# A graph network's scatter-adds without a bound on their index

## The chip, the cores and the metric

The kernel runs on one core of a Trainium2 chip. The time is the device time of one execution in microseconds (us). The kernel before took 2120.45 us, the median of three runs from 2118.93 to 2120.46 us.

## The reference

Two message passing layers run over a graph of 50,000 nodes and 25,000 edges, with 96 features a node. Cut to what matters here:

```python
h = relu(layernorm(x))                                 # layer 0
msg = relu(h[src] + edge_attr_96 @ W_edge.T + b_edge)
aggr = segment_sum(msg, dst, 50000)                    # a scatter-add by dst
x = x + mlp((1 + eps) * h + aggr)
h = relu(layernorm(x))                                 # layer 1
message = mlp_bn(concat[h[src], h[dst], edge_feat])
x = x + segment_sum(message, dst, 50000) + mlp_bn(h)   # a second scatter-add by dst
```

`mlp_bn` is a matrix product, a relu and a normalization over all edges (or all nodes). In both layers rows are gathered by the edges' indices, and messages are added to the rows of an array in HBM by `dst`.

## The kernel before, in words

The work has four stages, one after the other, each a block with a program for every engine:

- **Edge stage of layer 0** (`edge_phase_0`, tiles named `e_...`, lines 186 to 527). The 25,000 edges are cut into 49 groups of 4 tiles of 128 edges.
- **Node stage** (`node_phase`, tiles `n_...`): 98 groups of 512 nodes.
- **Edge stage of layer 1** (`edge_phase_1`, tiles `e_...` too, lines 755 to 1188): again 49 groups of 4 tiles. In the free time of TensorE, ScalarE and VectorE the same steps carry a part of the nodes' work: four node groups a step in the "u" part (the first half of the steps), five a step in the "y" part (from step 28).
- **Final stage** (`final_phase`, tiles `f_...`): the sum over all nodes.

An edge stage is a software pipeline: at step t, each engine works on groups of different age (`t.live(n)`, `t.group(n)`: the group that came in n steps ago). Semaphores link the engines.

GpSimd (POOL) only issues the indirect transfers there. Each moves 128 rows, one for each index in a column of an index tile: a gather from HBM to SBUF (line 323 in layer 0, line 900 in layer 1), or a scatter from SBUF to HBM that adds to the rows it meets (`compute_op=ALU.add`, lines 337 and 912). Per step:

- layer 0: twice (2 scatters of the group that came in 6 steps ago, 2 gathers of the new group);
- layer 1: twice (4 gathers, for source and destination, then 2 scatters of the group that came in 4 steps ago).

An index may occur in several tiles, so a pair of scatters waits until the pair before has landed (`wait_ge(scattered[u], pairs_landed(...))`); the indices of one scatter, and of the two of one pair, differ, since equal destinations within 256 edges are summed beforehand by a matrix product with a 0/1 matrix `S` (`e_same_dst`, made by VectorE in lines 412 and 1009). The others that wait for scatters are VectorE ahead of its copy of the scatter's indices (lines 421 and 1021) and ScalarE ahead of its copy of the sums to `tot` (lines 487 and 1069): both buffers have two slots. TensorE's product of layer 0 (line 506) waits for ScalarE's normalized rows `e_h` (line 471). The first scatter of layer 0 waits for 36 transfers of zeros to the array.

Each scatter carries `bounds_check=P * TILES - 1` (50303, the array's last row) and `oob_is_err=True`. The gathers carry neither. All indices lie within the array: edges from padding and repeated destinations go to its spare rows.

Of the kernel before, what the change touches and what calls it, by code (L numbers as in the profile page):

```python
# [33 lines left out]
ALU = mybir.AluOpType  # L34
# [3 lines left out]
P = 128  # L38
# [8 lines left out]
TILES = NT + 1  # L47
# [14 lines left out]
def done(g):  # L62

    return g + 1 + START
# [121 lines left out]
def edge_phase_0(nc, d, k):  # L186
    with Phase(nc, "e0") as ph:
# [8 lines left out]
        tot = ph.sb("tot", [P, 2, G, C])  # L196
# [33 lines left out]
        xs_in, scattered = ph.sems("xs_in", 4), ph.sems("scattered")  # L230
# [17 lines left out]
        with nc.Block() as block:  # L248
# [51 lines left out]
            @block.gpsimd  # L300
            def _(pool):
                ph.prime(pool)
                pool.memset(zero[:, :], 0.0).then_inc(zero_made, 1)
                pool.memset(k.ident[:, :], 0.0).then_inc(masks_filled, 1)
                pool.memset(first[:, :, :], 1.0).then_inc(masks_filled, 1)
                pool.wait_ge(masks_filled, 2)
                pool.affine_select(out=k.ident[:, :], in_=k.ident[:, :], compare_op=ALU.not_equal, fill=1.0,
                                   base=0, pattern=[[-1, P]], channel_multiplier=1).then_inc(masks_made, 1)

                for u in range(2):  # L310
                    pool.affine_select(out=first[:, u, :], in_=first[:, u, :], compare_op=ALU.is_gt, fill=0.0,
                                       base=u * P, pattern=[[-1, 2 * P]], channel_multiplier=1).then_inc(masks_made, 1)

                for u in range(2):
                    pool.iota(dumpi[:, u:G:2], pattern=[[0, G // 2]], base=DUMP + u, channel_multiplier=TILES).then_inc(masks_made, 1)

                def gather(t, j):
                    s = t.slot(0, 4)
                    if j == 0:
                        pool.wait_ge(gidx_made, done(t.group(0)))  # L320
                        pool.wait_ge(h_made, ago(t.group(0), 4))
                        settle_waits(pool, k.pool_mark)
                    pool.indirect_dma_start(out=xs[:, s, j, :], out_offset=None, in_=xrows,  # L323
                                            in_offset=bass.IndirectOffsetOnAxis(ap=gidx[:, s, j:j + 1], axis=0)).then_inc(xs_in[s], 16)

                def scatter(t, j):
                    g = t.group(6)
                    if j == 0:
                        pool.wait_ge(tot_out, done(g))
                        pool.wait_ge(sidx_made, done(g))  # L330
                        if not t.again(6, 1):
                            pool.wait_ge(agg0_zeroed, 16 * ZN)
                    if j == 2 or j == 0 and t.again(6, 1):
                        for u in range(2):
                            pool.wait_ge(scattered[u], pairs_landed(g, j // 2))
                        settle_waits(pool, k.pool_mark)
                    pool.indirect_dma_start(out=aggrows, out_offset=bass.IndirectOffsetOnAxis(ap=sidx[:, t.slot(6), j:j + 1], axis=0),  # L337
                                            in_=tot[:, t.slot(6), j, :], in_offset=None, compute_op=ALU.add,
                                            bounds_check=P * TILES - 1, oob_is_err=True).then_inc(scattered[j % 2], 16)

                def step(t):
                    for half in range(2):
                        if t.live(6):
                            for j in (2 * half, 2 * half + 1):
                                scatter(t, j)
                        if t.live(0):
                            for j in (2 * half, 2 * half + 1):
                                gather(t, j)

                steps(pool, step)  # L350
                for u in range(2):
                    pool.wait_ge(scattered[u], pairs_landed(EG))
# [402 lines left out]
def edge_phase_1(nc, d, k):  # L755
    with Phase(nc, "e1") as ph:
# [9 lines left out]
        tot = ph.sb("tot", [P, 2, G, C1])  # L766
# [84 lines left out]
        with nc.Block() as block:  # L851
# [32 lines left out]
            @block.gpsimd  # L884
            def _(pool):
                ph.prime(pool)
                pool.memset(msg[:, :, :, C:C1], 1.0).then_inc(ones_made, 1)
                pool.memset(nothing[:, :], 0.0).then_inc(nothing_made, 1)
                for v in range(4):
                    pool.sem_inc(uT_out[v], 16)  # L890

                def gather(t, j):
                    g, s = t.group(0), t.slot(0, 4)
                    if j == 0:
                        pool.wait_ge(gidx_made, done(g))
                        pool.wait_ge(s_made, ago(g, 4))
                        pool.wait_ge(d_made, ago(g, 4))
                        settle_waits(pool, k.pool_mark)
                    for v, (to, got) in enumerate(((hs, hs_in), (hd, hd_in))):
                        pool.indirect_dma_start(out=to[:, s, j, :], out_offset=None, in_=hrows,  # L900
                                                in_offset=bass.IndirectOffsetOnAxis(ap=gidx[:, s, v, j:j + 1], axis=0)).then_inc(got[s], 16)

                def scatter(t, j):
                    g = t.group(4)
                    if j == 0:
                        pool.wait_ge(tot_out, done(g))
                        pool.wait_ge(sidx_made, done(g))
                    if j == 2 or j == 0 and t.again(4, 1):
                        for u in range(2):
                            pool.wait_ge(scattered[u], pairs_landed(g, j // 2))  # L910
                        settle_waits(pool, k.pool_mark)
                    pool.indirect_dma_start(out=aggrows, out_offset=bass.IndirectOffsetOnAxis(ap=sidx[:, t.slot(4), j:j + 1], axis=0),  # L912
                                            in_=tot[:, t.slot(4), j, :], in_offset=None, compute_op=ALU.add,
                                            bounds_check=P * TILES - 1, oob_is_err=True).then_inc(scattered[j % 2], 16)

                def step(t):
                    for half in range(2):
                        if t.live(0):
                            for j in (2 * half, 2 * half + 1):
                                gather(t, j)  # L920
                        if t.live(4):
                            for j in (2 * half, 2 * half + 1):
                                scatter(t, j)

                steps(pool, step)
                for u in range(2):
                    pool.wait_ge(scattered[u], pairs_landed(EG))
# [478 lines left out]
```

## Time and profile before

| | |
|---|---|
| time, median of 3 runs | 2120.45 us |
| span of the profiled execution | 2116.0 us |
| time around that span, by the median | 4.45 us |
| busy: POOL | 1558.5 us (74%) |
| busy: TensorE matmul (PE) | 1425.8 us (67%) |
| busy: VectorE (DVE) | 1092.8 us (52%) |
| busy: ScalarE (ACT) | 677.6 us (32%) |
| mean granted TensorE clock | 0.863 |

For the profiled execution the profile gives its span alone, from its first to its last instruction; 4.45 us is the median time less this span. Busy times are sums over the four stages, which are limited by different engines, so a share of the span says little by itself. POOL's busy time in an indirect transfer is the time in which it writes the transfer's descriptors; the transfer itself runs afterwards on the 16 DMA engines.

### The profile page before, as it was taken

The numbers are of one execution on the slowest core, as the hardware profiler recorded it, in microseconds if no ns is written. First come the engines' busy times: TensorE is split into PE (matmuls) and PEld (weight loads), VectorE is DVE, ScalarE is ACT, GpSimd is POOL, SyncE is SP. The second block draws the span as 40 slices with busy tenths as digits, with TensorE's granted clock in tenths as the row PEclk, the third lists the DMA queues.
The fourth block names the chain that finished last, engine by engine and source line by source line (L and its number), as shares of the span: only waits on it lengthen the run. The fifth ranks groups of instructions, "written<-read, shape, count | busy, mean of one in ns | idle before, by whom it ended". The sixth has DMA issues, their size and how long they took to land. (4 is left out here: it accounts for less than half of the span.)

```text
span 2116.0 us, 33357 instructions
## 1 busy us (share of the span) xinstructions
PE 1425.8 (67%) x7262; PEld 1095.0 (52%) x7262; DVE 1092.8 (52%) x4111; ACT 677.6 (32%) x1671; POOL 1558.5 (74%) x1387
## 2 busy tenths in 40 slices
PE   2867776666666088888698888788698889861000
PEld 1655555555555055555366665556687778851000
DVE  3555555555554199999654444333222222211999
ACT  1222222222221077878533222222111111111665
POOL 4488888888886487777477777777777777774666
PEclk9999999999999999999799888987678866775555
DMA  8744444444443255556356555554445544423776
GB/s 319 225 92 94 92 95 94 94 94 93 89 94 51 47 190 198 192 195 199 129 167 174 138 121 140 145 131 97 88 101 115 109 94 100 97 36 57 238 235 215
DMA packets 195307, 278.90 MB, mean 132 GB/s; under 512 B 81798, under 2 KB 119686, under 8 KB 195246
## 3 DMA queue, kind: packets, MB, share of 16 engines
q1 hardware_dynamic: 119982, 229.88, 34.1%
q0 software_dynamic: 75264, 48.33, 18.2%
q8 instruction: 24, 0.39, 0.1%
q14 instruction: 37, 0.30, 0.0%
HBM read 162.03 MB, written 116.05 MB: 131 GB/s over the span
## 5 line engine op out<-in xcount | busy, mean ns | idle before, releaser
L337 POOL DMA_INDIRECT agg<-e_tot,e_scatter_idx x196 | 316.0, 1612 | 109.8 <-issue 56.8
L912 POOL DMA_INDIRECT agg<-e_tot,e_scatter_idx x196 | 313.4, 1599 | 79.9 <-issue 66.1
L323 POOL DMA_INDIRECT e_xs<-in_x,e_gather_idx x196 | 219.7, 1121 | 75.0 <-issue 59.3
L506 PE MATMUL e_ps_pre<-layer_w_e,e_eaT 97*128 97x96 f32 x392 | 129.2, 433 | 203.8 <-ACT e_h L471 177.9
L900 POOL DMA_INDIRECT e_h_src<-h,e_gather_idx x196 | 195.2, 996 | 60.5 <-issue 53.5
L900 POOL DMA_INDIRECT e_h_dst<-h,e_gather_idx x196 | 190.4, 972 | 59.7 <-issue 53.9
L506 PEld LDWEIGHTS e_ps_pre<-layer_w_e,e_eaT 97*128 97x128 f32 x392 | 104.9, 328 | 217.7 <-ACT e_h L471 164.8
L523 PEld LDWEIGHTS e_ps_tot<-e_msg,e_same_dst 128*128 128x128 f32 x784 | 171.0, 330 | 76.2 <-issue 71.6
L523 PE MATMUL e_ps_tot<-e_msg,e_same_dst 128*128 128x96 f32 x784 | 182.5, 427 | 4.4 <-DVE e_same_dst L412 4.4
L737 PEld LDWEIGHTS n_ps_w<-layer_w,n_r1T 97*128 97x128 f32 x784 | 95.5, 191 | 132.7 <-ACT n_r1T L655 115.7
L1021 DVE COPY e_scatter_idx<-all_scatter_row 128x4 int32 (+1 forms) x49 | 8.8, 180 | 299.6 <-DMA agg<-e_tot,e_scatter_idx 294.9
L421 DVE COPY e_scatter_idx<-all_scatter_row 128x4 int32 (+1 forms) x49 | 8.3, 170 | 292.5 <-DMA agg<-e_tot,e_scatter_idx 292.5
L1122 PE MATMUL e_ps_node<-e_w_out,e_node_in 97*128 97x96 f32 x784 | 130.9, 327 | 38.7 <-DVE all_x L965 38.7
L1112 PE MATMUL e_ps_node<-e_h1T,all_w_node 96*96 96x512 f32 x196 | 122.5, 711 | 48.8 <-ACT e_uT L1045 48.0
L1240 POOL TENSOR_TENSOR f_y<-f_y,f_agg 128x384 f32<-128x384 f32 x98 | 108.8, 1110 | 62.8 <-DVE f_agg L1284 42.6
L1122 PEld LDWEIGHTS e_ps_node<-e_w_out,e_node_in 97*128 97x128 f32 x784 | 120.3, 237 | 66.6 <-issue 35.4
L1069 ACT COPY e_tot<-e_ps_tot 128x388 f32<-128x388 f32 x49 | 23.6, 482 | 401.0 <-DMA agg<-e_tot,e_scatter_idx 400.2
L737 PE MATMUL n_ps_w<-layer_w,n_r1T 97*128 97x96 f32 x784 | 110.2, 283 | 51.8 <-ACT n_r1T L655 51.8
L615 POOL TENSOR_TENSOR n_agg<-n_h,n_agg 128x384 f32<-128x384 f32 x98 | 98.2, 1002 | 59.4 <-DVE n_h L711 58.4
L480 ACT ACTIVATE e_std<-e_var,all_ln_eps 128x12 f32<-128x12 f32 x49 | 14.9, 303 | 378.5 <-DVE e_var L432 378.5
L949 DVE COPY e_h1T<-e_ps_node 96x512 f32<-96x512 f32 x98 | 66.9, 683 | 127.2 <-PE e_ps_node L1104 127.1
L1302 ACT ACTIVATE f_y<-f_shift_row,f_agg 128x96 f32<-128x96 f32 x392 | 109.1, 361 | 52.0 <-DMA f_agg<-agg 49.0
(148 smaller groups left out, 3619.7 us busy)
## 6 DMA issues: line engine op xcount, KB each, us to landing
e_dst_row<-in_dst_row SPq DMA_DIRECT2D x98, 256.0 KB, 3.2
agg<-n_zero SPq DMA_DIRECT2D x49, 388.0 KB, 3.0
f_agg<-agg SPq DMA_DIRECT2D x49, 388.0 KB, 3.4
agg<-e_zero SPq DMA_DIRECT2D x36, 524.0 KB, 8.4
all_x<-in_x SPq DMA_DIRECT2D x49, 384.0 KB, 3.4
n_agg<-agg SPq DMA_DIRECT2D x98, 192.0 KB, 2.5
h<-n_h SPq DMA_DIRECT2D x98, 192.0 KB, 1.9
e_node_in<-h SPq DMA_DIRECT2D x98, 192.0 KB, 3.9
```

What stands on the lines that cost most here:

```text
L323: pool.indirect_dma_start(out=xs[:, s, j, :], out_offset=None, in_=xrows, in_offset=bass.IndirectOffsetOnAxis(ap=gidx[:, s, j:j + 1], axis ...
L337: pool.indirect_dma_start(out=aggrows, out_offset=bass.IndirectOffsetOnAxis(ap=sidx[:, t.slot(6), j:j + 1], axis=0), in_=tot[:, t.slot(6), ...
L506: T.matmul(ps_pre[s][:, j, :], eaT[:, s, j * P:(j + 1) * P], k.w_e0[:, :], start=True, stop=False)
L523: last = T.matmul(ps_tot[s][:, j, :], S[:, s, i, (j % 2) * P:(j % 2 + 1) * P], msg[:, s, i, :], start=(u == 0), stop=(u == 1))
L615: pool.tensor_tensor(agg[:, s, :, :], h0[:, t.slot(2), :, :], agg[:, s, :, :], ALU.add).then_inc(hh_made, 1)
L737: last = T.matmul(ps_2[s][:, j, :], r1T[:, s, j * P:(j + 1) * P], k.w2[:, :], start=True, stop=True)
L900: pool.indirect_dma_start(out=to[:, s, j, :], out_offset=None, in_=hrows, in_offset=bass.IndirectOffsetOnAxis(ap=gidx[:, s, v, j:j + 1], a ...
L912: pool.indirect_dma_start(out=aggrows, out_offset=bass.IndirectOffsetOnAxis(ap=sidx[:, t.slot(4), j:j + 1], axis=0), in_=tot[:, t.slot(4), ...
L1112: T.matmul(ps_u, k.w_node[:, :], h1T[:, v % 2, :], start=True, stop=True).then_inc(u_made, 1)
L1122: last = T.matmul(ps_n[y_slot(t, 0, v, 2)][:, j * C:(j + 1) * C], node_in[0:C1, s, j * P:(j + 1) * P], w_out[:, :], start=True, stop=True)
L1240: pool.tensor_tensor(y[:, s, :, :], y[:, s, :, :], agg[:, s, :, 0:C], ALU.add).then_inc(sum_made, 1)
L1302: last = A.activation(y[:, s, j, :], c_row[:, :], ACT.Copy, scale=agg[:, s, j, C:C1])
```

## The change

The bound goes from both scatters; nothing else is edited. What is added, and to which rows, stays. Each engine's instructions stand in the same order before and after, but for the register move that brought the bound ahead of each scatter, which is no longer there (POOLq MOVE at lines 337 and 912). After the change the gathers and the scatters are both without a bound; what still differs between them is the direction and the addition.

```diff
@@ -335,8 +335,7 @@
                     pool.indirect_dma_start(out=aggrows, out_offset=bass.IndirectOffsetOnAxis(ap=sidx[:, t.slot(6), j:j + 1], axis=0),
-                                            in_=tot[:, t.slot(6), j, :], in_offset=None, compute_op=ALU.add,
-                                            bounds_check=P * TILES - 1, oob_is_err=True).then_inc(scattered[j % 2], 16)
+                                            in_=tot[:, t.slot(6), j, :], in_offset=None, compute_op=ALU.add).then_inc(scattered[j % 2], 16)
@@ -910,8 +909,7 @@
                     pool.indirect_dma_start(out=aggrows, out_offset=bass.IndirectOffsetOnAxis(ap=sidx[:, t.slot(4), j:j + 1], axis=0),
-                                            in_=tot[:, t.slot(4), j, :], in_offset=None, compute_op=ALU.add,
-                                            bounds_check=P * TILES - 1, oob_is_err=True).then_inc(scattered[j % 2], 16)
+                                            in_=tot[:, t.slot(4), j, :], in_offset=None, compute_op=ALU.add).then_inc(scattered[j % 2], 16)
```

## Rows read from the trace of the kernel before

**Rows 1.** The page's 40 slices, 53 us each: busy tenths, and the clock.
```profile
PE   2867776666666088888698888788698889861000
POOL 4488888888886487777477777777777777774666
PEclk9999999999999999999799888987678866775555
```

**Rows 2.** Groups by line, POOL: line, operation, count, busy us, mean ns, idle, releasers.
```profile
L337 POOL DMA_INDIRECT agg<-e_tot,e_scatter_idx x196 | 316.0, 1612 | 109.8 <-issue 56.8 <-DMA agg<-e_zero 23.4 <-DMA agg<-e_tot,e_scatter_idx 16.0
L912 POOL DMA_INDIRECT agg<-e_tot,e_scatter_idx x196 | 313.4, 1599 | 79.9 <-issue 66.1 <-ACT e_tot L1069 8.8 <-DMA agg<-e_tot,e_scatter_idx 5.0
L323 POOL DMA_INDIRECT e_xs<-in_x,e_gather_idx x196 | 219.7, 1121 | 75.0 <-issue 59.3 <-DMA agg<-e_tot,e_scatter_idx 13.1 <-DVE e_gather_idx L383 2.6
L900 POOL DMA_INDIRECT e_h_src<-h,e_gather_idx x196 | 195.2, 996 | 60.5 <-issue 53.5 <-DMA agg<-e_tot,e_scatter_idx 7.0
```

**Rows 3.** Line 337: ns min/median/max, first and last start; time from start to landing.
```profile
L337 POOLq MOVE  x196: 29/29/29, 73.7 to 722.6; - x196
L337 POOL DMA_INDIRECT agg<-e_tot,e_scatter_idx x196: 1552/1594/2233, 74.6 to 724.7; - x196
...
DMA to landing us min/median/max: 3.1/3.3/5.0
```

**Rows 4.** Line 323, the gather of layer 0, the same view.
```profile
L323 POOL DMA_INDIRECT e_xs<-in_x,e_gather_idx x196: 940/1026/1807, 8.3 to 653.0; - x196
...
DMA to landing us min/median/max: 2.4/2.6/7.6
```

**Rows 5.** Timeline, layer 0, all engines: start us, length us, engine, what, idle before.
```profile
402.57 1.76 POOL L323 DMA_INDIRECT e_xs<-in_x,e_gather_idx  x1 [0.30 <-DMA agg<-e_tot,e_scatter_idx]
402.62 1.12 DVE L412 TENSOR_SCALAR e_same_dst<-e_dst_row,all_dst_f 128x256 f32<-128x256 int32 x4
...
404.63 1.62 POOL L337 DMA_INDIRECT agg<-e_tot,e_scatter_idx  x1 [0.30 <-issue]
406.56 1.58 POOL L337 DMA_INDIRECT agg<-e_tot,e_scatter_idx  x1 [0.30 <-issue]
408.44 1.03 POOL L323 DMA_INDIRECT e_xs<-in_x,e_gather_idx  x1 [0.30 <-issue]
409.77 0.98 POOL L323 DMA_INDIRECT e_xs<-in_x,e_gather_idx  x1 [0.30 <-issue]
411.05 1.62 POOL L337 DMA_INDIRECT agg<-e_tot,e_scatter_idx  x1 [0.30 <-issue]
...
418.02 1.62 POOL L337 DMA_INDIRECT agg<-e_tot,e_scatter_idx  x1 [0.30 <-issue]
```

**Rows 6.** Timeline, POOL, the end of layer 0's scatters.
```profile
698.48 1.55 POOL L337 DMA_INDIRECT agg<-e_tot,e_scatter_idx  x1 [2.51 <-DMA agg<-e_tot,e_scatter_idx]
700.34 1.55 POOL L337 DMA_INDIRECT agg<-e_tot,e_scatter_idx  x1 [0.30 <-issue]
704.60 1.55 POOL L337 DMA_INDIRECT agg<-e_tot,e_scatter_idx  x1 [2.71 <-ACT e_tot L487]
```

**Rows 7.** Timeline, layer 1: two scatters that are one step apart, DVE beside one.
```profile
1313.86 1.70 POOL L912 DMA_INDIRECT agg<-e_tot,e_scatter_idx  x1 [0.30 <-issue]
1314.34 1.13 DVE L1009 TENSOR_SCALAR e_same_dst<-e_dst_row,all_dst_f 128x256 f32<-128x256 int32 x4
...
1331.77 1.62 POOL L912 DMA_INDIRECT agg<-e_tot,e_scatter_idx  x1 [0.30 <-issue]
```

**Rows 8.** Waits between 300 and 600 us: who waited for whom, total us, times, longest.
```profile
DVE e_scatter_idx L421 <- DMA agg<-e_tot,e_scatter_idx: 137.8, 23, 6.3
PEld e_ps_pre L506 <- ACT e_h L471: 97.5, 22, 5.1
PE e_ps_pre L506 <- ACT e_h L471: 92.2, 22, 4.8
```

**Rows 9.** Stretches of 100 or 36 us: PE, PEld, DVE, ACT, POOL busy (instructions), clock, DMA.
```profile
400.00:500.00 100.00, 68.54 (x253) 54.75 (x254) 52.95 (x292) 24.23 (x61) 82.03 (x60) 1.00 0.47 93
...
1116.00:1152.00 36.00, 33.55 (x220) 24.24 (x219) 19.48 (x42) 13.28 (x22) 28.68 (x25) 1.00 0.64 165
...
1224.00:1260.00 36.00, 28.69 (x145) 19.54 (x145) 11.94 (x26) 9.47 (x16) 28.69 (x25) 0.80 0.57 134
...
1728.00:1764.00 36.00, 33.46 (x159) 29.34 (x158) 8.73 (x24) 4.38 (x8) 28.68 (x25) 0.58 0.43 86
...
1800.00:1836.00 36.00, 34.35 (x240) 32.09 (x239) 9.42 (x26) 4.38 (x8) 28.52 (x25) 0.83 0.52 114
```

**Rows 10.** Waits between 1060 and 2000 us.
```profile
ACT e_tot L1069 <- DMA agg<-e_tot,e_scatter_idx: 400.2, 45, 16.3
```

## The prediction

> **What bounds the kernel now.** I began with the slices of the page. In the two edge stages (slices 3 to 13 and 21 to 36) POOL stands at 7 or 8 tenths all the way, and no other engine is as even [rows 1]. The view of groups by line says what POOL does there: 392 scatters, 629 us, and 588 gathers; and what stands ahead of each instruction is nearly always "issue", that is, no wait that the profile knows [rows 2]. The timeline shows it instruction by instruction: each one begins 0.30 us after the one before, and that 0.30 is there ahead of every instruction alike. A step of layer 0 runs from the scatter at 404.63 to that at 418.02, 13.39 us, which is four scatters (1.62 or 1.58), four gathers and eight gaps of 0.30 [rows 5]. A step of layer 1 is 1331.77 - 1313.86 = 17.91 us with eight gathers [rows 7]. So POOL's instruction stream is the clock of both edge stages. The stretches agree: POOL is busy for 82.03 of 100 us in layer 0 and 28.7 of 36 in layer 1, and the rest is those gaps [rows 9].
>
> The waits say the same from the other side. VectorE (137.8 us in 300) and ScalarE (400.2 us in layer 1) stand still until a scatter has landed, so they are ahead of POOL, not behind it [rows 8, 10]. TensorE's wait for `e_h` in layer 0, 92.2 us in 22 steps, is VectorE's wait handed on: its row comes after that stop in program order [rows 8]. The node stage and the final stage issue no scatter, and the change does not touch them.
>
> **The change part by part.** The first part is the register move ahead of each scatter, 29 ns in POOL's queue [rows 3]. It costs nothing today: the gap is 0.30 us ahead of a gather, which has no move, and 0.30 ahead of a scatter [rows 5]. Its removal gives zero; if it did show, 392 x 0.029 = 11 us would be all.
>
> The second part is the scatter's own time on POOL. The trace has no scatter without a bound, so I bound it from both sides. Upper end: nothing changes, 1.61 us in layer 0 and 1.60 in layer 1 [rows 2]. Lower end: it becomes as short as a gather, which takes 128 indices too and has no bound: median 1.026 us in layer 0, at least 0.940 [rows 4]. I see no reason why it should be shorter than a gather; for the range I let it reach 1.00. The gap of about 0.6 us between the two kinds is the bound, the addition, the direction, or a mixture. The nearest row is the gather's. I take 1.12, the gathers' mean in layer 0 [rows 2], a tenth above their median, as room for what the addition keeps. That choice carries the whole forecast.
>
> The Trainium skill says something on this split: by "DMA: Bandwidth & Descriptors", Anatomy of one DMA, generating descriptors is a small and variable part, and many can be written before the extra ones show. If an addition needed more descriptors than a gather, they would by that rule be cheap, and the 0.6 us would be the bound's; the sum would be the one for a scatter of 1.00 us, below. No row before the change can show that.
>
> Sum, if POOL stays the limit: layer 0, 196 x (1.612 - 1.12) = 96 us; layer 1, 196 x (1.599 - 1.12) = 94 us; together 190 us. The scatters at the end of a stage, without gathers between, count too: there a pair waits 2.51 to 2.71 us after the last one's descriptors are written [rows 6]. I take the landing to follow the end of the writing: start to landing is 3.3 us for a scatter of 1.59 and 2.6 for a gather of 1.03, so 1.7 and 1.6 us after the end [rows 3, 4]. A shorter scatter then moves the next pair forward by its whole saving.
>
> What is late next? First, the wait for the pair before. It has 2.91 us between the end of a pair and the start of the next (0.30 + 1.03 + 0.30 + 0.98 + 0.30) and needs about 2.51 [rows 5, 6]. The saving lies before that stretch, not in it, so the slack of 0.4 us stays. In layer 1 four gathers lie there. Second, TensorE in layer 0: 68.54 us busy in 100, at the full clock [rows 9], is 9.2 us a step against a new step of 13.39 - 4 x 0.49 = 11.4 us. It fits, and its wait shrinks from 4.2 us a step (92.2 / 22) to about 2. VectorE, 53% busy, fits. Third, TensorE in layer 1, where the new step is 17.91 - 4 x 0.48 = 16.0 us, 10.7% shorter, or 3.9 us in a stretch of 36. Most stretches have room (28.69 busy at 1224). Three of those that I looked at have little: 2.45 us idle at 1116, 2.54 at 1728, 1.65 at 1800 [rows 9]. Their shortfalls are 1.5 + 1.4 + 2.3 = 5 us, and I take 10 with the start of the stage, where four steps of gathers come in at once. Against this, the stretch at 1728 was at 0.58 of the clock, thus mostly at 1.2 GHz, and did 159 matmuls, while that at 1116, at 2.4 GHz throughout, did 220 in the same busy time. TensorE is not short of capacity, it lacks clock, and the waits that come from POOL are the ones that get shorter. Last, the first dozen scatters of layer 0, which start while the zeroing has held everything up: I take off 4 us.
>
> So 190 - 10 - 4 = 176 us. The profiled execution's span is 2116.0 us, which gives 1940; with the 4.45 us by which the median of the runs lies above that span, 1944 us. I forecast **1945 us**. With the scatter at 1.00 the sum is 196 x 0.612 + 196 x 0.599 = 237, less 25 since TensorE takes more back, which gives 1908; with the scatter at 1.25 it is 71 + 68 = 139, less 8, which gives 1989. The forecast's own range is 1905 to 1990.
>
> **The rivals.**
>
> *The bound costs nothing*, and the addition is what makes a scatter longer than a gather. For it: the add is a real difference, which the gathers don't have, and the move is hidden. Against it: nothing in the rows. Then the time stays at 2120 us.
>
> *The gap is shared.* The scatter ends between 1.25 and 1.58 us, at 1.40 say: 196 x 0.212 + 196 x 0.199 = 81 us, nearly all of it kept, 2042 us.
>
> *TensorE becomes the limit of layer 1.* The four stretches of layer 1 have 2.45, 7.31, 2.54 and 1.65 us idle of 36, 3.5 on average [rows 9]. If all were like this mean, the clock stayed and half of the idle time stayed too, a stretch would give back 1.75 us rather than 3.9: 42 of the 94 us, so 2120 - 92 - 42 = 1986 us. Against it: the wait of 400.2 us that ScalarE has for scatters [rows 10].
>
> *Slower: VectorE gets in POOL's way.* Where the four `e_same_dst` instructions start as a gather starts, the gather takes 1.76 us rather than 1.03, 0.73 more [rows 5]. In layer 1 they fall 0.48 us after a scatter's start and cost it some 0.1 us [rows 7]. With other lengths POOL's instructions stand elsewhere. If in every step of layer 1 a start met them, it would cost 49 x 0.6 = 30 us beyond today's. A step saves 4 times what a scatter does, so this decides only if a scatter saves less than 0.6 / 4 = 0.15 us; at 0.03 us (12 us in all) the time would be 2120 + 30 - 12 = 2138 us. The Trainium skill has the rule in "SBUF — State Buffer", two separate sides: while VectorE holds the port pair that it shares with GpSimd, GpSimd can't write descriptors. By that rule, the 1.76 us row agrees; that of 1.70 agrees in small.
>
> **How the numbers follow.** Chances: forecast 0.42; TensorE limits layer 1 0.06; shared gap 0.20; no change 0.22; slower 0.10. A measurement of this kernel can tell about 0.2%, 4 us, from no change. Faster is 0.42 + 0.06 + 0.20 = 0.68, the same 0.22, slower 0.10. The range must reach to the case of no change, since its chance alone is over 0.2: 1908 to 2124 us, which leaves out slower and a little below.
>
> **What the changed profile would show.** The group of the scatters is where it is decided: near 1.1 us, the forecast; 1.6, no change; between, the shared gap. No move stands at those lines. A step between equal scatters is 11.4 us in layer 0 and 16.0 in layer 1, with gaps still of 0.30 us; if those before a pair grow, the landing does not follow the writing and my third step is wrong. TensorE's wait for `e_h` falls to about 2 us a step. In layer 1 ScalarE still waits for scatters; if instead POOL waits for `e_tot`, TensorE is the limit. The gathers' means stay near 1.12 us in layer 0 and 1.00 in layer 1; if those of layer 1 rise, VectorE is in the way. The node stage and the final stage keep their lengths. What would make the prediction wrong is above all the share of the bound in that 0.6 us, which no row of the kernel before separates.

## The result: faster by 1.6%, and none of it in the scatters

The changed kernel takes 2087.03 us (median of 4 runs, 2085.45 to 2089.31), the kernel before 2120.45 us beside it (2118.93 to 2120.87). The ratio is 0.984, with a 95% interval from 0.982 to 0.986: 33 us less, where the prediction had 176.

The groups by line, on the page of the kernel after (line, operation, count, busy us, mean ns, idle before), to be held against [rows 2]:

```profile
L337 POOL DMA_INDIRECT agg<-e_tot,e_scatter_idx x196 | 313.8, 1601 | 110.8 <-issue 58.8
L911 POOL DMA_INDIRECT agg<-e_tot,e_scatter_idx x196 | 315.0, 1607 | 81.9 <-issue 56.4
L323 POOL DMA_INDIRECT e_xs<-in_x,e_gather_idx x196 | 223.5, 1140 | 74.9 <-issue 58.9
```

The scatters of layer 0 went from 1612 to 1601 ns, those of layer 1 from 1599 to 1607: nothing. A step of layer 0 in the timeline of after, POOL alone (start us, length us), the counterpart of [rows 5]:

```profile
407.56 1.62 POOL L337 DMA_INDIRECT agg<-e_tot,e_scatter_idx  x1 [0.30 <-issue]
409.49 1.58 POOL L337 DMA_INDIRECT agg<-e_tot,e_scatter_idx  x1 [0.30 <-issue]
411.37 1.02 POOL L323 DMA_INDIRECT e_xs<-in_x,e_gather_idx  x1 [0.30 <-issue]
412.70 0.97 POOL L323 DMA_INDIRECT e_xs<-in_x,e_gather_idx  x1 [0.30 <-issue]
```

The lengths and the gaps are the same. The register moves are gone, and the gap of 0.30 us in which they stood stays. So where are the 33 us? The starts of the stages tell. Timeline of before, POOL, the first instruction of the node stage:

```profile
731.59 0.74 POOL L601 MEMSET n_zero<- 128x776 f32 x1 [5.32 <-issue]
```

and of after:

```profile
733.78 0.74 POOL L600 MEMSET n_zero<- 128x776 f32 x1 [5.24 <-issue]
```

Layer 1 begins with its first gather, which the view of the gathers' line gives as the first start: 1043.0 us before, and in after

```profile
L899 POOL DMA_INDIRECT e_h_src<-h,e_gather_idx x196: 940/953/1532, 1013.6 to 1857.2; - x196
```

Layer 0 is 2.2 us longer, the node stage 31.6 us shorter (1043.0 - 731.6 = 311.4; 1013.6 - 733.8 = 279.8), and from there to the end it is 1073.0 us before and 1073.2 after (spans 2116.0 and 2086.8). The whole gain lies in the stage that the change does not edit. In the page's slices it shows too (slices 15 to 19; compare [rows 1]):

```profile
PE   2876666677666179999598888878698889961000
POOL 4488888888886579998577877777777777764666
```

Here is one step of the node stage before, VectorE and POOL out of the timeline of all engines:

```profile
881.63 1.00 POOL L615 TENSOR_TENSOR n_agg<-n_h,n_agg 128x384 f32<-128x384 f32 x1 [0.61 <-DVE n_h L711]
...
882.90 0.83 POOL L620 TENSOR_TENSOR n_h<-all_x,layer_mean 128x384 f32 x1 [0.27 <-POOL n_agg L615]
883.09 0.65 DVE L701 SCALAR_TENSOR_TENSOR n_nbias<-n_mean_var,n_rstd 128x4 f32<-128x4 f32 x1
...
883.66 0.43 DVE L706 TENSOR_SCALAR n_h<-n_h,n_rstd 128x96 f32<-128x96 f32 x1
...
884.01 0.55 DVE L711 SCALAR_TENSOR_TENSOR n_h<-n_h,layer_rstd 128x384 f32<-128x384 f32 x1
...
884.74 1.00 POOL L615 TENSOR_TENSOR n_agg<-n_h,n_agg 128x384 f32<-128x384 f32 x1 [0.71 <-DVE n_h L711]
```

and one after (the same instructions, a line or so higher in the file):

```profile
880.75 1.00 POOL L614 TENSOR_TENSOR n_agg<-n_h,n_agg 128x384 f32<-128x384 f32 x1
...
881.34 0.43 DVE L700 SCALAR_TENSOR_TENSOR n_nbias<-n_mean_var,n_rstd 128x4 f32<-128x4 f32 x1
...
881.69 0.26 DVE L705 TENSOR_SCALAR n_h<-n_h,n_rstd 128x96 f32<-128x96 f32 x1
881.87 0.55 DVE L710 SCALAR_TENSOR_TENSOR n_h<-n_h,layer_rstd 128x384 f32<-128x384 f32 x1
...
882.01 1.09 POOL L619 TENSOR_TENSOR n_h<-all_x,layer_mean 128x384 f32 x1 [0.27 <-POOL n_agg L614]
...
883.36 1.00 POOL L614 TENSOR_TENSOR n_agg<-n_h,n_agg 128x384 f32<-128x384 f32 x1
```

Read the ends. Before, VectorE's bias (128x4, tiny) starts 0.19 us behind POOL's subtraction and ends at 883.74, just when the subtraction ends (883.73). After, it starts in POOL's add, ends with it (881.77 and 881.75), and `n_h` starts 0.14 us ahead of the subtraction; now it is the subtraction that is held, 1.09 us rather than 0.83. Each makes the other wait. The Trainium skill has the rule, in "SBUF — State Buffer" on the two sides: the port pair shared by VectorE and GpSimd is locked, not split; the bias's ends, which fall together with POOL's within 0.02 us, agree. The subtraction agrees too: here it ends 0.68 us behind the end of `n_h` (883.10 and 882.42), and again 0.68 us behind it where it took 1.25 us, in the rows at 779.75 below.

So the node loop has two cycles. In the slow one POOL waits for `n_h`: 1.00 (add) + 0.27 + 0.83 (subtraction) + 1.01 (product, `n_h`, handover) = 3.11 us. In the fast one POOL waits for none of VectorE's results: 1.00 (add) + 0.27 + 1.05 (subtraction, to the start of the next operation) + 0.30 (a third, short operation of POOL, on 128x96, up to the next add) = 2.62 us. POOL is then the limit. In the slow cycle that third operation falls in the time in which POOL waits for `n_h`. Groups by line between 760 and 1000 us, before:

```profile
L701 DVE SCALAR_TENSOR_TENSOR n_nbias<-n_mean_var,n_rstd 128x4 f32<-128x4 f32 x79 | 52.3, 662 | 0.0
L706 DVE TENSOR_SCALAR n_h<-n_h,n_rstd 128x96 f32<-128x96 f32 x79 | 33.8, 428 | 0.0
...
L615 POOL TENSOR_TENSOR n_agg<-n_h,n_agg 128x384 f32<-128x384 f32 x80 | 80.0, 1000 | 51.1 <-DVE n_h L711 51.1
```

and after:

```profile
L700 DVE SCALAR_TENSOR_TENSOR n_nbias<-n_mean_var,n_rstd 128x4 f32<-128x4 f32 x91 | 38.0, 418 | 0.0
L705 DVE TENSOR_SCALAR n_h<-n_h,n_rstd 128x96 f32<-128x96 f32 x91 | 24.6, 270 | 0.0
...
L614 POOL TENSOR_TENSOR n_agg<-n_h,n_agg 128x384 f32<-128x384 f32 x88 | 87.8, 998 | 5.2 <-DVE n_h L710 5.2
```

In 240 us there were 80 steps before and 88 after; the wait for `n_h` fell from 51.1 to 5.2 us.

Worked out from the starts of POOL's add, the intervals between two steps are (12th to 20th of the 97, us):

| kernel | intervals 12 to 20 | then |
|---|---|---|
| before | 2.82 2.82 2.91 2.96 **3.11** 3.01 3.00 3.01 3.11 | 3.03 on average |
| after | 2.82 2.83 2.91 2.96 **3.43** 2.79 2.62 2.62 2.62 | 2.62 |

Both go the same way up to the 15th. At the 16th, in the third step of the node loop's first pass, after has one long interval, and is fast from then on: about 77 intervals x 0.41 = 31.6 us. The rows of after at that place:

```profile
775.05 1.01 POOL L614 TENSOR_TENSOR n_agg<-n_h,n_agg 128x384 f32<-128x384 f32 x1 [0.61 <-DVE n_h L710]
776.32 0.83 POOL L619 TENSOR_TENSOR n_h<-all_x,layer_mean 128x384 f32 x1 [0.27 <-POOL n_agg L614]
...
778.48 1.00 POOL L614 TENSOR_TENSOR n_agg<-n_h,n_agg 128x384 f32<-128x384 f32 x1 [1.02 <-DVE n_h L710]
779.75 1.25 POOL L619 TENSOR_TENSOR n_h<-all_x,layer_mean 128x384 f32 x1 [0.27 <-POOL n_agg L614]
```

VectorE, over the same place:

```profile
777.44 0.55 DVE L710 SCALAR_TENSOR_TENSOR n_h<-n_h,layer_rstd 128x384 f32<-128x384 f32 x1
...
779.77 0.55 DVE L710 SCALAR_TENSOR_TENSOR n_h<-n_h,layer_rstd 128x384 f32<-128x384 f32 x1
```

`n_h` had ended at 777.99. In the slow cycle's other steps the add follows such an end by 0.1 to 0.2 us, and here by 0.49. The "1.02 <-DVE n_h" puts the whole wait down to VectorE, and 0.3 to 0.4 us of it are not VectorE's. They are not the transfer's either that the add also waits for: it was issued at 772.29, and such a transfer lands 2.5 to 3.0 us after its issue there. I call this time the hold. Behind it the subtraction (779.75) no longer stands clearly ahead of the next `n_h` (779.77): it starts 0.02 us ahead and is still the one that is held, 1.25 us. The experiments ask three things: what a scatter's time is made of, whether the hold is what turns the cycle, and what the hold hangs on.

### The profile page after: what moved, and what is told of

The parts are those of the page before. It is cut to its first block and busy times, and to the rows that moved or that the text cites. A ratio compares the mean times of both kernels' runs of the same rounds, so it can differ in the third digit from the quotient of the medians.

```text
span 2086.8 us, 32965 instructions
## 1 busy us (share of the span) xinstructions
PE 1436.2 (69%) x7262; PEld 1103.9 (53%) x7262; DVE 1060.9 (51%) x4111; ACT 678.4 (33%) x1671; POOL 1577.2 (76%) x1387
## 3 DMA queue, kind: packets, MB, share of 16 engines
q0 software_dynamic: 75264, 48.33, 19.2%
## 5 line engine op out<-in xcount | busy, mean ns | idle before, releaser
L337 POOL DMA_INDIRECT agg<-e_tot,e_scatter_idx x196 | 313.8, 1601 | 110.8 <-issue 58.8
L911 POOL DMA_INDIRECT agg<-e_tot,e_scatter_idx x196 | 315.0, 1607 | 81.9 <-issue 56.4
L323 POOL DMA_INDIRECT e_xs<-in_x,e_gather_idx x196 | 223.5, 1140 | 74.9 <-issue 58.9
L522 PEld LDWEIGHTS e_ps_tot<-e_msg,e_same_dst 128*128 128x128 f32 x784 | 171.0, 330 | 75.6 <-issue 71.7
L1092 PEld LDWEIGHTS e_ps_tot<-e_msg,e_same_dst 128*128 128x128 f32 x784 | 120.8, 233 | 11.9 <-issue 11.9
L1092 PE MATMUL e_ps_tot<-e_msg,e_same_dst 128*128 128x97 f32 x784 | 125.4, 314 | 0.0
```

The source lines that it names most:

```text
L522: last = T.matmul(ps_tot[s][:, j, :], S[:, s, i, (j % 2) * P:(j % 2 + 1) * P], msg[:, s, i, :], start=(u == 0), stop=(u == 1))
L1092: last = T.matmul(ps_tot[:, j, :], S[:, s, i, (j % 2) * P:(j % 2 + 1) * P], msg[:, s, i, :], start=(u == 0), stop=(u == 1))
```

## The experiments

### One layer at a time

`l0_only` drops the bound at line 337 alone, `l1_only` at line 912 alone.

```diff
-    in_=tot[...], in_offset=None, compute_op=ALU.add,
-    bounds_check=P * TILES - 1, oob_is_err=True)
+    in_=tot[...], in_offset=None, compute_op=ALU.add)
```

> The bound is dropped in layer 0's scatters only. The changed kernel left the scatters at 1.60 us and the edge stages at 13.4 and 17.9 us a step; its gain of some 33 us stands in the node stage, where a step went from 3.03 to 2.62 us. Theory A (the moves that are gone from POOL's program ahead of the node stage shift where POOL is held up once at the start of the node loop, and that flips the order in which POOL and VectorE meet): this kernel has the same program up to and through the node stage as the changed one, so a node step is 2.62 us and the time about 2087. Theory B (the bound-less scatters of layer 1, or the whole of both, give the gain in their own stages): half of it, about 2104. Theory C (the node stage's mode hangs on anything in the program): undetermined.

Measured: 2084.42 us, ratio 0.983 (0.981 to 0.985): all of the gain. The scatters are unchanged; the 16th interval is 3.42 and 2.62 follows.

> The bound is dropped in layer 1's scatters only. Theory A: the program up to the end of the node stage is that of the kernel before, so a node step stays at 3.03 us and the time at 2120. Theory B: about 2104. If the scatter of layer 1 itself gained anything, the time falls below 2120 by 196 times that.

Measured: 2117.83 us, ratio 1.000 (0.998 to 1.001): nothing. Intervals of 3.03 us, no hold. What works is thus in the program ahead of the node stage, and reaches into it.

### The moves put back

`moves`, on the kernel after:

```diff
+    bound = pool.alloc_register("bound0")
...
+    pool.reg_mov(bound, P * TILES - 1)      # ahead of each scatter, layer 1 alike
     pool.indirect_dma_start(...)
```

> The changed kernel (no bound) with a register move of the same constant put back ahead of each scatter, so that POOL's program has the length that it had before. Theory A in its narrow form (length of POOL's program decides): node step 3.03 us, time 2120. Rival (the bound itself decides, in the instruction or in when the last scatter of layer 0 lands): node step 2.62 us, time 2087.

Measured: 2088.06 us, ratio 0.984 (0.981 to 0.987). The expectation was missed, since the kernel was not the one meant: the page counts 32965 instructions, as many as for the kernel after, so no move was issued (nothing reads the registers). The run says nothing of the moves.

### The fast order written into the kernel before

`phase_before`: the bounds stay, and POOL's subtraction waits for VectorE's bias of the same step.

```diff
     pool.wait_ge(hh_made, ago(g, 2))
+    if t.live(10):
+        pool.wait_ge(nb_made, done(t.group(10)))
     pool.tensor_tensor(h0[:, s, :, :], ...)
```

> The kernel before, bounds and all, with one wait more in the node stage: POOL starts its subtraction for h0 only after VectorE has made the n_nbias of the same step. Theory (two modes: in the slow one POOL's h0 starts just ahead of VectorE's n_nbias, which then takes 0.65 us instead of 0.42 and n_h's scaling 0.43 instead of 0.26, after which POOL waits 0.6 for VectorE): the wait makes the fast order hold in every step, so a node step is about 2.6 us and the time 2085 to 2090 though the bounds are there. Rival (the order is only a sign of something else, such as the transfers): the step stays at 3.03, or grows by the wait.

Measured: 2083.79 us, ratio 0.984 (0.981 to 0.986), intervals of 2.62 us from the 11th on. Bounds on every scatter, and the whole gain. In its timeline the subtraction waits 0.35 us for the bias and then needs 1.00 rather than 1.09:

```profile
880.06 1.00 POOL L615 TENSOR_TENSOR n_agg<-n_h,n_agg 128x384 f32<-128x384 f32 x1
881.42 1.00 POOL L622 TENSOR_TENSOR n_h<-all_x,layer_mean 128x384 f32 x1 [0.35 <-DVE n_nbias L703]
```

`phase_after` is the kernel after with the same wait.

> The changed kernel with one wait more: POOL's h0 subtraction waits until VectorE's bias of the same step is done, so the fast order is written into the program. Theory (the order of VectorE and POOL in a node step is all that the change won): the same time as the changed kernel, 2084 to 2088 us, since it is in the fast cycle already; node intervals 2.62 us, from about the 11th on. If the change won anything besides (a cheaper scatter, say), this kernel would beat the kernel before with the same wait (2083.8 us) by as much; by the theory the two agree within 4 us. Rival (the wait costs POOL time where the cycle is fast already): over 2092 us.

Measured: 2087.57 us, ratio to before 0.984 (0.981 to 0.987). With the order fixed, bound and no bound (2083.79, 2082.05 to 2088.59; and 2087.57, 2080.65 to 2091.94) can't be told apart: to within the some 5 us that these intervals leave, the order is all that the change won.

### The length of POOL's program ahead of the node stage

Layer 0's bounds put one move ahead of each scatter that is written in POOL's program, 52 places ahead of the node loop (the first and last steps are written out, the middle is a loop of four). Without them the node loop stands 52 instructions earlier. The next four kernels move it with increments of a semaphore that nobody waits for, after layer 0's last scatter:

```diff
+    for _ in range(52):                     # 76 or 20 in the others
+        pool.sem_inc(k.pool_mark, 1)
```

> The changed kernel with 52 semaphore increments (64 bytes of program each, 17 ns each) on POOL after the last scatter of layer 0, while it is in flight. 52 is the number of moves that the change took out of POOL's program ahead of the node stage, so that stage's code lies where it lay before. Nobody waits for the semaphore. Theory A (where the node loop's code lies decides whether POOL is held up by 0.4 us in the loop's first pass, and that flips the order): no hold, node step 3.03 us, time about 2120 without any bound. Rival (the bounds on the scatters themselves decide): step 2.62, time 2087.

> The kernel before, bounds and all, with 76 such increments at the same place: 76 = 128 - 52, so that the node loop's code lies where it lies in the changed kernel, but for a whole 8 KB. If program is fetched in pieces of 8 KB (37 fetches of 0.30 MB in all before), the node loop is cut at the same instruction as in the changed kernel: POOL is held up once in the loop's first pass, node step 2.62 us, time about 2087 though all bounds are there. Rival (position matters in another way, or the bound itself): step 3.03, time 2120.

> The kernel before with 20 such increments at the same place. Theory A: by the place where the changed kernel is held up, the cut still lies outside the node loop (it moves to 6 instructions behind the loop's end), so no hold, step 3.03 us and 2120. Rival (any disturbance of POOL ahead of the node stage flips it): step 2.62, time 2087.

> The changed kernel with 20 increments of a mark on POOL after layer 0's last scatter: a program 20 instructions longer up to the node loop, where 52 brought the slow cycle back and where the changed kernel's hold stood about 24 instructions into the loop's body. Theory (the hold is tied to a place in the program's length): it moves some 20 instructions towards the loop's start, from the third step of its first pass to the first, so a long interval at the 14th rather than the 16th, or none. If it still stands in the loop and turns the cycle: 2.62 us afterwards and 2087 us; if it comes too early to turn it, as the memset at the step ahead of the loop did: 3.01 us and 2120 us. Rival (the hold is not tied to the length, but goes with the missing bounds): 3.43 us at the 16th interval and 2087 us as before.

| kernel | bounds | loop's place against after | 16th interval | then | us | ratio (95%) |
|---|---|---|---|---|---|---|
| after | no | 0 | 3.43 | 2.62 | 2087.03 | 0.984 (0.982 to 0.986) |
| `after_n20` | no | +20 | 3.11 | 3.03 | 2119.55 | 0.998 (0.997 to 1.000) |
| `after_n52` | no | +52 | 3.12 | 3.03 | 2115.51 | 0.999 (0.998 to 1.000) |
| before | yes | +52 | 3.11 | 3.03 | 2120.45 | 1 |
| `before_n20` | yes | +72 | 3.11 | 3.03 | 2120.54 | 1.002 (1.000 to 1.004) |
| `before_n76` | yes | +128 | 3.40 | 2.62 | 2092.27 | 0.989 (0.986 to 0.991) |

Each ratio is against the kernel before run beside it, whose median was between 2117.80 and 2120.64 us. Twenty idle instructions take the whole gain away from the changed kernel, and 76 give most of it to the kernel before (25.5 us against the 2117.80 beside it; the rest I did not take apart). The hold is there at 0 and at +128, at the same step, and not at 20, 52 and 72. `gather_bound`, below, has 52 moves more than the kernel before ahead of the loop and stands at +104: 3.10 at the 16th, and then 3.03.

This fits program code that is fetched in pieces of 128 instructions. The page has two instruction queues, one with packets of 16 KB (q8) and one with packets of 8 KB (q14: 37 packets, 0.30 MB before). In the second, one packet moves with the length, by the view of its packets in short windows. The kernel after has none from 776.2 to 779.2 us and two from 779.2 to 779.5 (the held add starts at 778.48). At 0 and at +128 there are two such packets 0.8 to 1.2 us behind the start of the 17th add, and at the other lengths a single one near there. The other packet is earlier in them: 6.2 us ahead of that add at +20, about 21 us at +52, some 35 us at +72, 46 us at +104. The longer the program, the earlier it comes, until 128 brings it back. So POOL's program does come in pieces of that length. What the hold itself is stays open: it lies ahead of the packet, no packet of this queue falls in it, and at 20, 52, 72 and 104 the packet comes without a long interval.

### A late POOL instruction made by hand

If the hold is the cause and not a companion, a delay of another kind must do the same. On the kernel before, a memset of an unused tile on POOL ahead of the add, once, in the last step ahead of the loop:

```diff
+    if t.count is not None and t.group(0) == 15:
+        pool.memset(idle[:, :], 0.0)        # 128x400; then 128x700, 950, 1200
     pool.tensor_tensor(agg[:, s, :, :], ...)
```

> The kernel before, bounds and all, with one memset of an unused 128x400 tile on POOL ahead of its n_agg add of the node loop's group 15, once in the whole program: a single delay of about 0.4 us. Theory (the node loop has two cycles, and one late POOL instruction at the right place throws it from the slow one to the fast one for good): the intervals between POOL's n_agg adds are near 3.4 us once and 2.62 us afterwards rather than 3.03, the node stage is about 31 us shorter, and the time about 2087 us. Rival (length or position of POOL's program decides, not a delay): 2120 us and 3.03 us an interval. If the delay falls where it does not flip the order: 2121 us.

Measured: 2120.71 us, ratio 1.000 (0.999 to 1.002). The 13th interval is 3.19, then 2.82, 2.96, 3.10, 3.01. The order turned for that step only: the bias took 0.14 us, the product 0.84.

> The kernel before with one memset on POOL, once, at the place of the run with 128x400 elements, but 128x700 long: about 0.7 us of delay instead of the 0.4 that turned the order of one step only. Theory (a single late POOL instruction throws the node loop into the fast cycle, if it is late enough to let VectorE's bias, product and n_h start first): VectorE's bias takes 0.14 us at that step and stays short, the intervals between POOL's n_agg adds are one of 3.4 to 3.6 us and then 2.62, and the time is about 2088 us. Rival (the cycle can't be turned by a single delay, and the hold seen in the fast runs is only a companion of another cause): intervals of 3.0 us again and 2120 us.

Measured: 2123.14 us, ratio 1.000 (0.999 to 1.002); 3.44, 2.49, 2.96, 3.10. Bias and product were short, `n_h` took 1.19 us. Timeline of this kernel, VectorE (POOL's subtraction started at 772.36):

```profile
772.12 0.18 DVE L704 SCALAR_TENSOR_TENSOR n_nbias<-n_mean_var,n_rstd 128x4 f32<-128x4 f32 x1
772.23 0.26 DVE L709 TENSOR_SCALAR n_h<-n_h,n_rstd 128x96 f32<-128x96 f32 x1
772.40 1.19 DVE L714 SCALAR_TENSOR_TENSOR n_h<-n_h,layer_rstd 128x384 f32<-128x384 f32 x1
```

> As the runs with a memset of 128x400 and of 128x700 elements at the same place, now of 128x950, about 0.9 us. With 700 VectorE's bias and product came first, but its n_h (start 772.40) began 0.04 us after POOL's subtraction (772.36) and took 1.19 us rather than 0.55, and the step fell back. Theory (a single delay suffices once all three of VectorE's instructions are ahead): POOL's subtraction starts near 772.6, n_h takes 0.55, intervals of 2.62 us follow for good, time about 2088 us. Rival (no single delay can turn it from this place, the last step ahead of the loop, where POOL's gap between add and subtraction is 0.08 us and not 0.27): 3.01 us again and 2121 us.

> As the runs with a memset of 400, 700 and 950 ahead of the n_agg add in the last step ahead of the loop, now 128x1200, about 1.1 us, once in the program. With 950 POOL's subtraction began at 771.11 and VectorE's n_h at 771.15, again 0.04 us too late. Theory (whoever starts first keeps the other out, and the order lasts): subtraction near 771.35 behind n_h, one interval near 3.9 us, and then 2.62 us for good: 2088 us. Rival (what is turned at the last step ahead of the loop falls back, since the gap ahead of the subtraction grows from 0.08 to 0.22 and 0.27 us there): 3.01 us and 2121 us.

Measured: 2119.91 (ratio 0.999, 0.998 to 1.001) and 2119.83 us (0.999, 0.998 to 1.001). In all three of the longer ones `n_h` starts 0.04 us behind the subtraction. That is no accident, and makes it likely that no length would do at this step, against what I had expected of the last one. Timeline of the kernel with 128x1200, POOL:

```profile
771.49 1.00 POOL L618 TENSOR_TENSOR n_agg<-n_h,n_agg 128x384 f32<-128x384 f32 x1
772.57 0.83 POOL L623 TENSOR_TENSOR n_h<-all_x,layer_mean 128x384 f32<-128x384 f32 x1
```

and VectorE:

```profile
771.91 0.59 DVE L704 SCALAR_TENSOR_TENSOR n_nbias<-n_mean_var,n_rstd 128x4 f32<-128x4 f32 x1
772.43 0.26 DVE L709 TENSOR_SCALAR n_h<-n_h,n_rstd 128x96 f32<-128x96 f32 x1
772.61 1.20 DVE L714 SCALAR_TENSOR_TENSOR n_h<-n_h,layer_rstd 128x384 f32<-128x384 f32 x1
```

The bias is held until the add ends (772.49), so `n_h` follows that end by 0.12 us, whatever the delay. The subtraction follows it by 0.08, 0.04 us ahead of `n_h`, and wins. In the loop's steps POOL's gap there is 0.27 us, and `n_h` can win. None of the four lengths kept the fast order ahead of the loop; in the loop the kernel after keeps it. So I put the memset there, between add and subtraction in the third of the eight steps of the loop's body:

```diff
     pool.tensor_tensor(agg[:, s, :, :], ...)
+    if t.count is None and t.pos == 2:
+        pool.memset(idle[:, :], 0.0)        # 128x400; then 128x900
```

> The kernel before with a memset of an unused 128x400 tile on POOL between the n_agg add and the h0 subtraction, in the third of the eight steps of the node loop's body, thus at the step at which the changed kernel has its hold, and again every eighth step. Theory (a POOL delay of 0.4 us at that step throws the loop into the fast cycle): from the 16th interval on VectorE's bias takes 0.14 to 0.27 us in most steps, the intervals are 2.62 us but for one of up to 3.0 in each eight; the time is 2087 us plus at most 10 times 0.4, so 2087 to 2092. Rival (a delay does not turn it): 3.01 us and, with the memsets in POOL's waiting time, 2120 to 2124 us.

Measured: 2119.9 us, ratio 1.000 (0.998 to 1.001), 3.03 us. The memset filled the gap of 0.27 us, and moved the subtraction by only some 0.06, to 779.87. The bias (779.90) took 0.14, but the product 0.84.

> As the run with a memset of 128x400 in the third step of the node loop's body, now 128x900, about 0.85 us. The one of 400 moved POOL's subtraction only from 779.81 to 779.87, 0.03 us ahead of VectorE's bias, since 0.27 us of the gap ahead of the subtraction was there anyway; bias took 0.14 us, but the product 0.84. Theory (the loop turns as soon as POOL's subtraction begins behind VectorE's bias, product and n_h): subtraction near 780.3, n_h 0.55 us, intervals of 2.62 us from there, and one longer by up to 0.6 us in each eight, since the memset comes back in each pass: 2087 to 2094 us. Rival (a POOL delay does not turn it): 3.01 us and 2120 to 2124 us.

Measured: 2087.49 us, ratio 0.985 (0.982 to 0.988). The intervals from the 15th: 2.97, 3.10, 3.11, and then 2.62, with one of 2.84 in each eight (the memset). The moment of the turn, POOL:

```profile
776.06 1.00 POOL L616 TENSOR_TENSOR n_agg<-n_h,n_agg 128x384 f32<-128x384 f32 x1 [0.71 <-DVE n_h L714]
777.00 0.85 POOL L618 MEMSET n_idle<- 128x900 f32 x1
777.81 1.09 POOL L623 TENSOR_TENSOR n_h<-all_x,layer_mean 128x384 f32 x1
```

and VectorE:

```profile
777.43 0.14 DVE L704 SCALAR_TENSOR_TENSOR n_nbias<-n_mean_var,n_rstd 128x4 f32<-128x4 f32 x1
777.49 0.42 DVE L709 TENSOR_SCALAR n_h<-n_h,n_rstd 128x96 f32<-128x96 f32 x1
777.67 0.55 DVE L714 SCALAR_TENSOR_TENSOR n_h<-n_h,layer_rstd 128x384 f32<-128x384 f32 x1
```

A kernel with all its bounds and with useless work added is as fast as the changed one. With that one thing is shown: a delay of POOL in the loop turns the cycle. One limit stays: this delay comes back every eighth step, so that a single one is enough is seen only in the kernels with the hold.

### What a scatter's 1.60 us are made of

`no_add` is the kernel after with `compute_op=ALU.bypass` on both scatters; the sums over edges are left out.

> The changed kernel with plain scatters, without the addition: rows that are met a second time are overwritten, so the sums over edges are left out where a destination has several tiles. It tells what makes a scatter of 1.60 us longer than a gather of 1.03. Theory (the addition): a scatter takes about 1.0 us, a step of layer 0 falls from 13.4 to about 11.1 and of layer 1 from 17.9 to about 15.6, and the time by up to 220 us, less what TensorE takes in layer 1. Rival (the direction, HBM as the target): still 1.60 and the time stays at 2087 or so.

Measured, in a single execution: 1840.46 us. Page, groups by line and DMA queues of this kernel:

```profile
L337 POOL DMA_INDIRECT agg<-e_tot,e_scatter_idx x196 | 208.4, 1064 | 129.8 <-issue 79.5
L911 POOL DMA_INDIRECT agg<-e_tot,e_scatter_idx x196 | 196.8, 1004 | 75.1 <-issue 61.9
...
q0 software_dynamic: 31360, 48.33, 10.7%
```

A scatter without an addition is as long as a gather. The whole gap is the addition's: 196 x 0.537 + 196 x 0.603 = 223 us, and 37 us more from gathers that are held less (1140 to 973 ns in layer 0); of these 260, 249 reach the span. The queue shows what goes with it. The line of the same queue of the kernel after:

```profile
q0 software_dynamic: 75264, 48.33, 19.2%
```

The bytes are the same (48.33 MB). 31,360 packets are 32 for each of the 980 indirect transfers. With additions there are 43,904 more, 112 for each of the 392 scatters: 144 packets rather than 32. They come with 0.57 us more of POOL's time; if the packets are what costs it, that is about 5 ns each. No run varies their number by itself.

`gather_bound` is the kernel before with a bound on the 588 gathers too.

```diff
     in_offset=bass.IndirectOffsetOnAxis(ap=gidx[...], axis=0),
+    bounds_check=P * TILES - 1, oob_is_err=True)
```

> The kernel before with a bound on all 588 gathers too, the same as on its scatters. Theory (a bound costs POOL nothing in an indirect transfer): gathers stay at 1.12 us in layer 0 and 0.98 in layer 1, the gap ahead of them stays 0.30 us with a register move in it, and the edge stages keep their lengths; the time is 2120 us, or about 2087 if the longer program moves a hold into the node loop. Rival (a bound costs, but an addition hides it, so only a plain transfer shows it): gathers of up to 1.6 us, up to 588 x 0.55 = 320 us more, near 2400 us; with 0.1 us each it would be 59 us more, near 2180.

Measured: 2153.69 us, ratio 1.016 (1.014 to 1.018). It is slower, and neither expectation holds as put: a bound does cost a plain transfer something, and less than the rival's 0.1 us. The view of line 323 in this kernel (ns min/median/max), beside [rows 4]:

```profile
L323 POOLq MOVE  x196: 29/29/29, 7.7 to 659.1; - x196
L323 POOL DMA_INDIRECT e_xs<-in_x,e_gather_idx x196: 1006/1089/1784, 8.6 to 663.5; - x196
```

and of line 901:

```profile
L901 POOL DMA_INDIRECT e_h_src<-h,e_gather_idx x196: 1006/1027/1630, 1053.5 to 1921.9; - x196
```

A bound costs a gather 0.063 us (medians 1.026 to 1.089 and 0.966 to 1.027); 588 x 0.063 = 37 us, and the span grew by 36.4. The gap stays 0.30 us, so the move is free here too. On a scatter that adds, the same bound costs nothing that shows: medians of 1594 ns with and 1587 without it in layer 0, 1588 and 1596 in layer 1. Why the one pays and the other doesn't is open.

## Why the prediction was wrong

**The first part** (the register move costs nothing in a gap of 0.30 us) held: the gap is 0.30 without moves, and also with moves ahead of every gather.

**The second part** is where it failed: "The nearest row is the gather's. I take 1.12". The scatter's own time was 1.60 with and without the bound. The 0.6 us lay between two kinds of transfer that differ in three ways (bound, addition, direction), and I took the gap for the bound's almost whole, since that was what the change took away. The rows had no such split, as I wrote; but "Against it: nothing in the rows" stood under the rival *the bound costs nothing*, which had 0.22. A row on the page could have raised it: 75,264 packets of that queue for 980 transfers are 76.8 each, no whole number, so the kinds of transfer did not make the same number of them.

**The sentence on the Trainium skill** ("DMA: Bandwidth & Descriptors", Anatomy of one DMA: many descriptors before the extra ones show) pushed the same way, towards the bound. The runs go against what I drew from it: the addition does make more packets, 112 for each scatter, and it costs 0.57 us. The measurement decides.

**The third part**, what is late next and what TensorE takes back, was not tried by the change, as no step became shorter. In the kernel without additions, where the scatters do fall to 1.0, 249 of 260 us reach the span, 11 us less than the sum; I had allowed 25 at a scatter of 1.00. But 37 of the 260 us come from shorter gathers, which I had expected to keep their lengths. The model of POOL as the edge stages' clock was good in the main; it had the wrong number in it, and no term for the gathers. One of its readings was off as well: the 2.71 us of [rows 6] is a wait for ScalarE's `e_tot` and not for the pair before, which leaves 2.51.

**"The node stage and the final stage keep their lengths"** failed by 31.6 us for the node stage, and this is the whole result. I had looked at POOL's and VectorE's collisions in the edge stages only [rows 5, 7], where four `e_same_dst` cost a gather 0.73 us, and priced the rival *slower: VectorE gets in POOL's way* from them. Collisions of the two engines were the right thing to look for, but they decided in another stage and with the other sign. The rows between 700 and 1000 us would have shown a 128x4 operation of 662 ns and POOL's 51.1 us of waits for `n_h`: a loop in which the start times decide who waits, and which a small delay within it can turn.

**The rivals**: *the bound costs nothing* was right on the scatters, but its 2120 us was not the time. *The gap is shared* and *TensorE becomes the limit* needed a shorter scatter. The time lay within the range of 1908 to 2124 us by luck, by a way that none of the cases had.

## What to carry to other kernels

Where two operations differ in several attributes, the gap between them belongs to none until one attribute is changed alone; count their DMA packets first. A change of 1 to 2% that comes with no change in the lines it edits should be looked for in the intervals of every loop, above all where two engines hold each other up and start within 0.1 us of each other: such a loop can have two steady cycles, and which one it falls into may hang on the length of the program ahead of it. Then don't keep the lucky version, but write the good order into the program: one wait made the slow kernel as fast as the lucky one, with and without the bounds.

## What the runs showed of the hardware

- An indirect scatter of 128 rows that adds makes 144 packets, a plain one or a gather 32, and takes POOL 1.60 us rather than 1.00.
- The bound costs a gather 0.063 us and an adding scatter nothing measurable; the register move that brings it hides in the 0.30 us between two indirect transfers.
- In the node stage VectorE's and POOL's operations hold one another up: a 128x4 operation of 0.14 us takes 0.65 when it starts 0.19 us behind a POOL subtraction of 0.83, and ends with it; the other way round the subtraction takes 1.09, and ends 0.68 us behind VectorE's `n_h`. The edge is narrow: with the subtraction 0.04 us ahead `n_h` was held, with 0.02 us ahead the subtraction was.
- A memset on POOL didn't hold VectorE's bias (0.14 us beside a memset of 0.85).
- POOL was held once, some 0.3 to 0.4 us, in the first pass of a loop, with 0 and with 128 instructions more ahead of it and not with 20, 52, 72 or 104. The step grew from 3.11 to 3.43 us, and the stage shrank by 31 us.
- A packet of 8 KB in an instruction queue goes with POOL's program: with 20 instructions more it came some 7 us earlier, and with 128 it was back.
